# A state-space loop whose B*du product stays in PSUM for the scan

## The chip, the cores and the metric

One Trainium2 chip, all 8 cores. The time is that of one execution on the device, in microseconds, of the slowest core; each core works on its own part of the batch. The profile below is of one execution, taken on the slowest core.

## The reference, cut to what matters

The program is a four-layer network (token embedding, attention, mixtures of experts, a two-way LSTM in an expert layer, and others, each followed by a layer norm). The change touches one layer, a Mamba block that runs forward and backward over the sequence:

```
delta = softplus(dt @ dt_w + dt_b)
A     = -exp(A_log)
dA    = exp(delta[..., None] * A)
dBu   = delta[..., None] * Bm[:, :, None, :] * x[..., None]
h_t   = dA_t * h_{t-1} + dBu_t          # for every channel e and state n
y_t   = einsum('be,n', h_t, C_t)        # sum over the 16 states
y     = y + x * D_skip;  y = y * silu(z);  out = y @ out_w
```

There are 256 inner channels, 16 states, and 196 token columns on a core (sequences of 49 positions side by side).

## The kernel before

Channels lie on the 128 partitions, two halves (`k` = 0, 1); the two directions are `d` = 0 (forward) and 1 (backward). The 16 states are cut into four groups (`g`) of G = 4. A chunk is one `(d, g, k)`: 128 partitions by 4 x 196 = 784 columns; there are 16 chunks, and 8 groups of two chunks (both halves `k` share the B and C of a group). `TOK` is 196.

For each chunk the engines do this, coupled by semaphores alone:

- PE spreads B of the group over all partitions (`spread_b`, L808: four matmuls with a selector matrix) and likewise C (`spread_c`, L816).
- ACT makes the decays dA = exp(-A*delta) (L908, four instructions), two buffers deep, and copies the spread C of a group from PSUM to SBUF (L914, `cs`).
- DVE multiplies du = delta*x with the spread B in PSUM (`inputs`, L1008) and puts the product into SBUF (`db`, two buffers). Then it runs `tensor_tensor_scan` (L1031) over all 784 columns: state = dA*state + dBu, result `hs` in SBUF. It issues the product of chunk c+1 ahead of the scan of chunk c.
- POOL multiplies the states with C (L928, `hc = hs * cs`).
- PE sums the four states of `hc` into a PSUM bank of the chunk's half (`sum_states`, L829: four fp32 matmuls with the identity, eight in the profile since each is two there), accumulating over the four groups.

At the end of a direction DVE takes the sums (`keep`, L1015 for the forward one; L1017, L1019, L1020 for the backward one, which also adds both and applies the gate). The very last chunk's product with C is done by DVE (L1038). Then come the output projection (PE, L851), the residual (DVE, L1042) and a layer norm.

PSUM before: banks 0 and 1 hold B of the even groups, 4 and 5 B of the odd ones, 2 and 3 hold C, 6 and 7 hold the sums of k = 0 and k = 1. The order of PE in the loop over groups is: sums of chunk (i, 0), B of group i+2, sums of (i, 1), C of group i+2.

Of the kernel before, what the change touches and what calls it, by code (L numbers as in the profile page):

```python
# [11 lines left out]
ALU = mybir.AluOpType  # L12
# [718 lines left out]
def mamba(core):  # L731
# [7 lines left out]
    NG = S // G  # L739
# [13 lines left out]
    da = [[carve(G * TOK).rearrange("p (n x) -> p n x", n=G) for _ in range(2)] for _ in range(2)]  # L753
    db, hs, hc, cs = ([carve(G * TOK).rearrange("p (n x) -> p n x", n=G) for _ in range(2)] for _ in range(4))

    one_e, small, poly, corr = db[0], hs[0], hs[1], hc[0]
    vec = [core.vec(f"ss_vec{d}", 0, 46).rearrange("p (k v) -> p k v", k=K) for d in range(2)]
# [3 lines left out]
    with ExitStack() as ctx:  # L761
# [12 lines left out]
        s_b, s_c, s_ck, s_da, s_db, s_sc, s_hc, s_y, s_out, s_gated, s_y2 = (sem(n) for n in (  # L774
            "b_spread", "c_spread", "c_copied", "decay_ready", "input_ready", "scanned", "read_out", "y_mm", "y_kept", "gated", "out_mm"))
        two = lambda bank: ps[:, bank:bank + 2, 0:K * TOK]
# [6 lines left out]
        with nc.Block() as block:  # L783
            @block.tensor
            def _(pe):
# [17 lines left out]
                def spread_b(i):  # L803
                    d, g = groups[i]
                    if i >= 2:
                        pe.wait_ge(s_db, K * (i - 1))
                    for n in range(G):
                        mm = pe.matmul(ps[:, b_bank(i) + n // 2, (n % 2) * TOK:(n % 2 + 1) * TOK], sel[:, G * g + n, :], parts[:, d, :], start=True, stop=True)  # L808
                    mm.then_inc(s_b, 1)

                def spread_c(i):
                    d, g = groups[i]
                    if i:
                        pe.wait_ge(s_ck, i)
                    for n in range(G):
                        mm = pe.matmul(ps[:, 2 + n // 2, (n % 2) * TOK:(n % 2 + 1) * TOK], sel[:, S + G * g + n, :], parts[:, d, :], start=True, stop=True)  # L816
                    mm.then_inc(s_c, 1)

                def sum_states(i, k):
                    d, g = groups[i]  # L820
                    c = K * i + k
                    if g == 0 and d:
                        pe.wait_ge(s_out, k + 1)
                    if c == LAST:
                        pe.wait_ge(s_last_hc, 1)
                    else:
                        pe.wait_ge(s_hc, c + 1)
                    for n in range(G):
                        mm = pe.matmul(ps[:, 6 + k, 0:TOK], core.ident[:, :], hc[c % 2][:, n, :], start=(g == 0 and n == 0),  # L829
                                       stop=(g == NG - 1 and n == G - 1))  # L830
                    mm.then_inc(s_y, 1)
# [4 lines left out]
                spread_b(0)  # L836
                spread_c(0)
                pe.wait_ge(s_dl, 2)
                spread_b(1)
                spread_c(1)  # L840
# [15 lines left out]
            def _(act):  # L856
# [42 lines left out]
                next_part(slice(96, D), 2)  # L899
                act.wait_ge(s_neg, 3)  # L900
                for c, (d, g, k) in enumerate(chunks):
                    i = c // K
                    if g == 0 and k == 0:
                        act.wait_ge(s_dl, d + 1)
                    if c >= 2:
                        act.wait_ge(s_sc, c - 1)
                    for n in range(G):
                        act.activation(by_pos(da[d][c % 2][:, n, :])[:, :, body[d]], by_pos(delta[:, K * d + k, :])[:, :, body[d]], ACT.Exp,  # L908
                                       scale=neg_a[:, K * d + k, G * g + n:G * g + n + 1]).then_inc(s_da, 1)
                    if k == 0:  # L910
                        act.wait_ge(s_c, i + 1)
                        if i >= 2:
                            act.wait_ge(s_hc, K * (i - 1))
                        act.copy(pair(cs[i % 2]), two(2)).then_inc(s_ck, 1)  # L914
                n_act(act)

            @block.gpsimd
            def _(pool):
# [4 lines left out]
                for c in range(LAST):  # L923
                    pool.wait_ge(s_ck, c // K + 1)
                    pool.wait_ge(s_sc, c + 1)
# [5 lines left out]
            def _(dve):  # L931
# [68 lines left out]
                def inputs(c):  # L1000
# [4 lines left out]
                    if c >= 2:  # L1005
                        dve.wait_ge(s_sc, c - 1)
                    spread_b = two(b_bank(i)).rearrange("p b (n x) -> p b n x", n=2)
                    dve.tensor_tensor(db[c % 2].rearrange("p (b n) x -> p b n x", b=2), spread_b,  # L1008
                                      du[:, K * d + k, :].unsqueeze(1).unsqueeze(1).broadcast_to([D, 2, 2, TOK]), ALU.mult).then_inc(s_db, 1)

                def keep(d):
                    for k in range(K):
                        dve.wait_ge(s_y, K * NG * d + K * (NG - 1) + k + 1)
                        if d == 0:
                            dve.scalar_tensor_tensor(y[:, k, :], xc[:, k, :], vec[d][:, k, 6:7], ps[:, 6 + k, 0:TOK], ALU.mult, ALU.add).then_inc(s_out, 1)  # L1015
                        else:
                            step.link(dve.scalar_tensor_tensor(x[:, k, :], xc[:, K + k, :], vec[d][:, k, 6:7], ps[:, 6 + k, 0:TOK], ALU.mult, ALU.add))  # L1017
                            dve.wait_ge(s_out, k + 1)
# [17 lines left out]
                dve.wait_ge(s_ck, len(groups))  # L1036
                dve.wait_ge(s_y, LAST - 1)
# [1541 lines left out]
```

## Time and profile before

| what | value |
|---|---|
| times of three runs | 819.83, 816.56, 865.11 us; median 819.83 |
| profiled execution | 815.83 us, its span 812.9 us (slowest core, 6) |
| spans of the cores | 802.3 to 812.9 us |
| PE / DVE / ACT / POOL busy | 76% / 59% / 36% / 12% of the span |
| state-space layer | about 82 to 175 us of the span; its loop 109 to 172 |

In the rows, times are microseconds from the span's start; PE is the matmul part of TensorE, PEld its weight loads, DVE is VectorE, ACT ScalarE, POOL GpSimd. `region` is a large SBUF tile that holds most of the loop's buffers, `banks` is PSUM. A row of the timeline gives start, duration, engine, line, operation, output <- inputs, shapes, count, and in brackets the idle time of the engine ahead of it with what ended it.

### The profile page before, as it was taken

The page shows a single profiled execution, that of the slowest core. Times are in us where ns is not written, and L with a number is a line of the kernel's source. Part 1 is how long each engine was busy: PE and PEld are TensorE (multiplying, and loading weights), DVE is VectorE, ACT ScalarE, POOL GpSimd, SP SyncE. Part 2 cuts the span into 40 slices and gives each one's busy share as a digit, 9 for nine tenths or more (in the row PEclk, how much of TensorE's full clock was granted, in tenths as well). Part 3 has the DMA queues.
Part 4 walks back from the last instruction along what each step waited for, and adds up shares of the span by engine and source line. Part 5 has one row for each costly group of instructions (what it writes and reads, how often), then busy time and mean ns, then how long its engine had stood idle before and what let it go on. Part 6 is the DMA issues. An engine that isn't in the chain of part 4 may idle for free. (4 is left out here: it accounts for less than half of the span.)

```text
span 812.9 us, 20538 instructions; the slowest of 8 cores (802.3 to 812.9 us)
## 1 busy us (share of the span) xinstructions
PE 620.2 (76%) x8737; PEld 535.3 (66%) x8737; DVE 480.9 (59%) x1333; ACT 291.5 (36%) x810; POOL 94.5 (12%) x169
## 2 busy tenths in 40 slices
PE   4888445666688977777777777777896879798777
PEld 2677334555577867566666666666795469798766
DVE  1267699964765561567777777777413436365643
ACT  1223754512555857122222222222344333122243
POOL 0000034511133130000000000000000100820200
PEclk9969569859799999889999999999999789899899
DMA  8993000000104311910000000000692020685100
GB/s 253 333 348 128 1 0 1 1 0 1 72 1 175 105 37 70 321 70 4 3 4 3 4 4 3 4 3 4 199 335 114 0 97 15 187 291 165 34 1 5
DMA packets 13765, 69.02 MB, mean 85 GB/s; under 512 B 1520, under 2 KB 4970, under 8 KB 10474
## 3 DMA queue, kind: packets, MB, share of 16 engines
q1 hardware_dynamic: 13674, 67.72, 25.4%
q8 instruction: 68, 1.11, 0.6%
q14 instruction: 23, 0.19, 0.1%
HBM read 67.56 MB, written 0.15 MB: 83 GB/s over the span
## 5 line engine op out<-in xcount | busy, mean ns | idle before, releaser
L1589 PE MATMUL banks<-region,el_ht 128*32 128x256 f16 x6144 | 189.7, 277 | 60.5 <-DVE el_ht L1642 56.1
L1589 PEld LDWEIGHTS banks<-region,el_ht 128*32 128x32 f16 x6144 | 157.9, 98 | 92.4 <-DVE el_ht L1642 79.3
L1599 ACT ACTIVATE el_z<-el_z 128x96 f32<-128x96 f32 x96 | 27.2, 283 | 148.0 <-DVE el_z L1625 148.0
L2189 PE MATMUL banks<-h,region 128*128 128x196 f32 x320 | 60.2, 339 | 2.3 <-DMA region<-in_m_w 2.0
L2189 PEld LDWEIGHTS banks<-h,region 128*128 128x128 f32 x320 | 56.0, 197 | 3.3 <-DVE region L2250 2.2
L829 PE MATMUL banks<-region,ident 128*128 128x196 f32 x128 | 33.0, 417 | 24.7 <-POOL region L928 21.0
L1616 DVE STREAM_TRANSPOSE el_turned<-banks 128x256 f32<-128x256 f32 x96 | 43.3, 451 | 11.2 <-PE banks L1589 8.1
L1238 PE MATMUL banks<-region 128*128 128x196 f32 x256 | 46.3, 332 | 0.4 <-ACT region L1351 0.4
L829 PEld LDWEIGHTS banks<-region,ident 128*128 128x128 f32 x128 | 27.7, 241 | 28.2 <-POOL region L928 24.3
L1238 PEld LDWEIGHTS banks<-region 128*128 128x128 f32 x256 | 42.4, 190 | 1.8 <-issue 1.0
L1630 DVE SCALAR_TENSOR_TENSOR el_pair<-el_z 128x64 f32<-128x64 f32 x98 | 22.1, 226 | 34.7 <-ACT el_z L1599 33.6
L2250 DVE TENSOR_TENSOR region<-m_sg,banks 128x392 f32<-128x392 f32 x40 | 22.5, 562 | 32.4 <-ACT m_sg L2238 32.3
L2238 ACT ACTIVATE m_sg<-banks 128x392 f32<-128x392 f32 x40 | 19.9, 497 | 60.3 <-PE banks L2189 60.3
L1993 POOL MEMSET region<- 49x16 f32 x2 | 0.2, 122 | 335.9 <-POOLq L1697 335.9
L1031 DVE TENSOR_TENSOR_SCAN region<-region 128x784 f32<-128x784 f32 x16 | 38.9, 2435 | 0.0
L2198 PE MATMUL banks<-region 128*128 128x196 f32 x160 | 32.5, 342 | 6.0 <-DVE region L2259 6.0
L1604 ACT ACTIVATE el_tc<-el_z 128x32 f32<-128x32 f32 x98 | 22.5, 229 | 39.4 <-DVE el_z L1632 39.4
L1625 DVE SCALAR_TENSOR_TENSOR el_z<-el_z,wh_scale,region 128x128 f32<-128x128 f32 x96 | 33.8, 352 | 1.7
L908 ACT ACTIVATE region<-region,ss_neg_a 128x192 f32<-128x192 f32 x64 | 23.9, 445 | 26.4 <-DVE region L1031 24.5
L1351 ACT ACTIVATE region<-banks,wh_bias 128x196 f32<-128x196 f32 x64 | 30.0, 583 | 9.2 <-PE banks L1238 9.2
L2198 PEld LDWEIGHTS banks<-region 128*128 128x128 f32 x160 | 28.1, 197 | 6.9 <-DVE region L2259 6.9
L696 ACT ACTIVATE moe_hid<-banks,small 128x196 f32<-128x196 f32 x64 | 22.1, 424 | 28.6 <-PE banks L653 28.5
(411 smaller groups left out, 1131.9 us busy)
## 6 DMA issues: line engine op xcount, KB each, us to landing
region<-in_m_w SPq DMA_DIRECT2D x16, 960.0 KB, 12.7
region<-in_moe_w SPq DMA_DIRECT2D x4, 2048.0 KB, 24.4
region<-in_el_wi SPq DMA_DIRECT2D x8, 1024.0 KB, 5.0
region<-in_el_wh SPq DMA_DIRECT2D x4, 2048.0 KB, 31.3
region<-in_eb_w SPq DMA_DIRECT2D x4, 1920.0 KB, 18.6
region<-m_comb SPq DMA_DIRECT2D x16, 392.0 KB
region<-in_ef_w SPq DMA_DIRECT2D x4, 1024.0 KB, 9.0
region<-m_comb SPq DMA_DIRECT2D x16, 98.0 KB
```

Of the source, the lines that this page charges most:

```text
L829: mm = pe.matmul(ps[:, 6 + k, 0:TOK], core.ident[:, :], hc[c % 2][:, n, :], start=(g == 0 and n == 0), stop=(g == NG - 1 and n == G - 1))
L908: act.activation(by_pos(da[d][c % 2][:, n, :])[:, :, body[d]], by_pos(delta[:, K * d + k, :])[:, :, body[d]], ACT.Exp, scale=neg_a[:, K * ...
L1031: dve.tensor_tensor_scan(flow(flat(hs[c % 2]), d), flow(flat(da[d][c % 2]), d), flow(flat(db[c % 2]), d), 0.0, ALU.mult, ALU.add).then_inc ...
L1238: mm = pe.matmul(ps[:, z_bank(u), i * TOK:(i + 1) * TOK], halves(core.lx(d))[:, k, g * D:(g + 1) * D], xs[e % 2][:, k, :], start=(k == 0), ...
L1351: ins = act.activation(zx[:, d, :, at:at + BATCH].rearrange("p n b -> p b n"), by_pos(ps[:, z_bank(u), i * TOK:(i + 1) * TOK]), ACT.Identi ...
L1589: mm = pe.matmul(ps[32 * j:32 * j + 32, d, 0:WIDE], ht[d][:, k, 32 * e:32 * e + 32], parts[:, d, k, e, j, w, :, :], start=(n == 0 and w == ...
L1599: act.activation(z[d][:, INNER], take(INNER), ACT.Tanh, scale=0.5).then_inc(s_gate[d], 1)
L1604: act.activation(tc[d][:, :], z[d][:, COLS:COLS + G1], ACT.Tanh, scale=2.0 ** -(t + 1)).then_inc(s_tc[d], 1)
L1616: dve.transpose(turned[d][:, :], ps[:, d, 0:WIDE]).then_inc(s_turned[d], 1)
L1625: dve.scalar_tensor_tensor(z[d][:, 0:COLS], z[d][:, 0:COLS], unscale, zx[:, d, at(t, d), :], ALU.mult, ALU.add).then_inc(s_z[d], 1)
L2189: mm = pe.matmul(ps[:, bank(p) + j, i * TOK:(i + 1) * TOK], w[:, j, u * D:(u + 1) * D], h[:, :], start=True, stop=True)
L2198: mm = pe.matmul(ps[:, 6, 0:TOK], core.m64(g % M64_SLOTS)[1][:, u, :], hu[:, at:at + TOK], start=False, stop=(p == PAIRS - 1 and i == 1))
```

## The change

- The product of B and du is written to PSUM (`db` is now banks 4-5 and 6-7, 784 adjacent columns of each pair), and the scan reads it there.
- B of a group has one place only, banks 0-1. It is spread once the product of the group before's second chunk is done, in the order sums of (i-1, 0), B of group i+1, first half of C of group i+1, sums of (i-1, 1), second half of C.
- C has one bank (2), filled with two of its four states at a time; ACT copies each half by itself (`keep_c`, 392 columns), the next group's two copies right after the exponentials of the group's second chunk. POOL waits for both.
- Both sums stand in one bank (3), so `keep` waits for both before it reads either; `keep(0)` is moved ahead of the scan of the second backward chunk, and PE waits for both of its instructions before the first backward sum.
- A temporary of the softplus (`one_e`) moves to the buffer `cs[1]`.

```diff
-    db, hs, hc, cs = ([carve(G * TOK)... for _ in range(2)] for _ in range(4))
+    hs, hc, cs = ([carve(G * TOK)... for _ in range(2)] for _ in range(3))
...
-        b_bank = lambda i: 4 * (i % 2)
+        db = [flat(ps[:, b:b + 2, :])[:, 0:G * TOK] for b in (4, 6)]
+        SUMS = 3
...
                 def spread_b(i):
-                    if i >= 2:
-                        pe.wait_ge(s_db, K * (i - 1))
+                    if i:
+                        pe.wait_ge(s_db, K * i)
-                        mm = pe.matmul(ps[:, b_bank(i) + n // 2, ...
+                        mm = pe.matmul(ps[:, n // 2, ...
-                def spread_c(i):
-                    if i:
-                        pe.wait_ge(s_ck, i)
-                    for n in range(G):
-                        mm = pe.matmul(ps[:, 2 + n // 2, ...
+                def spread_c(i, half):
+                    if i or half:
+                        pe.wait_ge(s_ck, 2 * i + half)
+                    for n in range(HG):
+                        mm = pe.matmul(ps[:, 2, n * TOK:(n + 1) * TOK], ...
                 def sum_states(i, k):
-                    if g == 0 and d:
-                        pe.wait_ge(s_out, k + 1)
+                    if g == 0 and d and k == 0:
+                        pe.wait_ge(s_out, K)
-                        mm = pe.matmul(ps[:, 6 + k, 0:TOK], ...
+                        mm = pe.matmul(ps[:, SUMS, k * TOK:(k + 1) * TOK], ...
-                for i in range(len(groups)):
-                    more = i + 2 < len(groups)
-                    sum_states(i, 0)
+                for i in range(len(groups) + 1):
+                    more = i + 1 < len(groups)
+                    if i:
+                        sum_states(i - 1, 0)
                     if more:
-                        spread_b(i + 2)
-                    sum_states(i, 1)
+                        spread_b(i + 1)
+                        spread_c(i + 1, 0)
+                    if i:
+                        sum_states(i - 1, 1)
                     if more:
-                        spread_c(i + 2)
+                        spread_c(i + 1, 1)
...
+                def keep_c(i, half):
+                    act.wait_ge(s_c, 2 * i + half + 1)
+                    if i >= 2 and half == 0:
+                        act.wait_ge(s_hc, K * (i - 1))
+                    act.copy(flat(cs[i % 2][:, HG * half:HG * half + HG, :]), ps[:, 2, 0:HG * TOK]).then_inc(s_ck, 1)
-                    if k == 0:
-                        act.wait_ge(s_c, i + 1)
-                        if i >= 2:
-                            act.wait_ge(s_hc, K * (i - 1))
-                        act.copy(pair(cs[i % 2]), two(2)).then_inc(s_ck, 1)
+                    if c == 0:
+                        keep_c(0, 0)
+                        keep_c(0, 1)
+                    if k == K - 1 and i + 1 < len(groups):
+                        keep_c(i + 1, 0)
+                        keep_c(i + 1, 1)
...
                 def keep(d):
+                    dve.wait_ge(s_y, K * NG * (d + 1))
                     for k in range(K):
-                        dve.wait_ge(s_y, K * NG * d + K * (NG - 1) + k + 1)
...
                     if c + 1 < len(chunks):
                         inputs(c + 1)
+                    if d and g == 0 and k == K - 1:
+                        keep(0)
                     ...
-                    dve.tensor_tensor_scan(flow(flat(hs[c % 2]), d), flow(flat(da[d][c % 2]), d), flow(flat(db[c % 2]), d), 0.0,
+                    dve.tensor_tensor_scan(flow(flat(hs[c % 2]), d), flow(flat(da[d][c % 2]), d), flow(db[c % 2], d), 0.0,
-                    if d and g == 0 and k == K - 1:
-                        keep(0)
```

## Rows read from the trace of the kernel before

**Rows 1.** The page: head line and the busy times of the engines.

```profile
span 812.9 us, 20538 instructions; the slowest of 8 cores (802.3 to 812.9 us)
...
PE 620.2 (76%) x8737; PEld 535.3 (66%) x8737; DVE 480.9 (59%) x1333; ACT 291.5 (36%) x810; POOL 94.5 (12%) x169
```

**Rows 2.** Stretches: length, busy time per engine, granted PE clock, DMA share, GB/s.

```profile
118.00:145.00 27.00, 13.69 (x87) 11.43 (x84) 25.71 (x15) 13.24 (x32) 13.26 (x8) 1.00 0.00 1
...
175.00:190.00 15.00, 9.17 (x37) 7.36 (x37) 8.28 (x13) 4.80 (x13) 0.12 (x1) 0.77 0.00 0
190.00:225.00 35.00, 24.73 (x184) 20.89 (x185) 20.60 (x44) 12.82 (x26) 6.24 (x11) 0.80 0.12 42
```

**Rows 3.** Timeline, all engines, one chunk of the steady loop.

```profile
120.11 0.97 DVE L1008 TENSOR_TENSOR region<-banks,region 128x784 f32<-128x784 f32 x1
120.11 1.85 POOL L928 TENSOR_TENSOR region<-region 128x784 f32<-128x784 f32 x1 [1.78 <-PE banks L829]
121.00 2.61 DVE L1031 TENSOR_TENSOR_SCAN region<-region 128x784 f32<-128x784 f32 x1
...
122.02 1.59 PE L829 MATMUL banks<-region,ident 128*128 128x196 f32 x8 [1.70 <-POOL region L928]
123.28 0.43 PEld L808 LDWEIGHTS banks<-ss_parts,ss_sel 128*128 128x128 bf16 x4
...
123.64 1.49 ACT L908 ACTIVATE region<-region,ss_neg_a 128x192 f32<-128x192 f32 x4 [1.44 <-DVE region L1031]
123.74 0.97 DVE L1008 TENSOR_TENSOR region<-banks,region 128x784 f32<-128x784 f32 x1
```

**Rows 4.** Timeline, DVE, the first scan, before POOL's first h*C product.

```profile
110.92 1.78 DVE L1031 TENSOR_TENSOR_SCAN region<-region 128x784 f32<-128x784 f32 x1
```

**Rows 5.** Timeline, the chunk in which POOL has more lead.

```profile
141.88 1.85 POOL L928 TENSOR_TENSOR region<-region 128x784 f32<-128x784 f32 x1 [1.78 <-PE banks L829]
142.23 0.97 DVE L1008 TENSOR_TENSOR region<-banks,region 128x784 f32<-128x784 f32 x1 [0.49 <-DVE region L1031]
143.12 2.24 DVE L1031 TENSOR_TENSOR_SCAN region<-region 128x784 f32<-128x784 f32 x1
```

**Rows 6.** Timeline, the softplus of the second direction beside POOL's first product.

```profile
105.63 1.26 POOL L922 TENSOR_TENSOR region<-region 128x392 f32<-128x392 f32 x1 [61.10 <-DVE region L980]
...
106.05 1.26 DVE L977 SCALAR_TENSOR_TENSOR region<-region 128x392 f32<-128x392 f32 x1
...
107.34 0.57 DVE L968 TENSOR_TENSOR region<-region 128x392 f32<-128x392 f32 x1
```

**Rows 7.** Groups by shape, DVE, 78 to 180: count, busy us, mean ns, idle before.

```profile
L265 DVE TENSOR_TENSOR ln_newton<-ln_square 128x196 f32<-128x196 f32 x2 | 0.7, 362 | 5.6 <-ACT ln_square L277 5.6
...
L1042 DVE TENSOR_TENSOR res<-banks,h 128x196 f32<-128x196 f32 x1 | 0.4, 362 | 0.7 <-PE banks L851 0.7
```

**Rows 8.** Timeline, DVE: products of chunks 2 and 15, twelve between them.

```profile
112.83 0.97 DVE L1008 TENSOR_TENSOR region<-banks,region 128x784 f32<-128x784 f32 x1
...
160.03 0.97 DVE L1008 TENSOR_TENSOR region<-banks,region 128x784 f32<-128x784 f32 x1
```

**Rows 9.** Timeline, ACT: copies out of PSUM of 392 and 784 columns.

```profile
84.21 0.49 ACT L858 COPY region<-banks 128x392 f32<-128x392 f32 x1 [4.10 <-PE banks L788]
...
128.67 0.79 ACT L914 COPY region<-banks 128x784 f32<-128x784 f32 x1
```

**Rows 10.** Timeline, keep(0) on DVE and the sums behind it.

```profile
145.29 0.72 DVE L1015 SCALAR_TENSOR_TENSOR ss_y<-region,small,banks 128x196 f32<-128x196 f32 x2
...
145.73 2.46 PEld L829 LDWEIGHTS banks<-region,ident 128*128 128x128 f32 x8 [3.88 <-DVE ss_y L1015]
```

**Rows 11.** Timeline, the end of the loop.

```profile
160.92 4.28 DVE L1031 TENSOR_TENSOR_SCAN region<-region 128x784 f32<-128x784 f32 x2
...
163.66 3.18 POOL L928 TENSOR_TENSOR region<-region 128x784 f32<-128x784 f32 x1 [1.78 <-issue]
...
166.89 5.59 PE L829 MATMUL banks<-region,ident 128*128 128x196 f32 x16 [2.22 <-POOL region L928]
169.98 0.42 DVE L1017 SCALAR_TENSOR_TENSOR region<-region,small,banks 128x196 f32<-128x196 f32 x1 [2.31 <-PE banks L829]
```

More of the change, by code:

```diff
@@ L753, in mamba @@
     da = [[carve(G * TOK).rearrange("p (n x) -> p n x", n=G) for _ in range(2)] for _ in range(2)]
-    db, hs, hc, cs = ([carve(G * TOK).rearrange("p (n x) -> p n x", n=G) for _ in range(2)] for _ in range(4))
-    one_e, small, poly, corr = db[0], hs[0], hs[1], hc[0]
+    hs, hc, cs = ([carve(G * TOK).rearrange("p (n x) -> p n x", n=G) for _ in range(2)] for _ in range(3))
+    one_e, small, poly, corr = cs[1], hs[0], hs[1], hc[0]
     vec = [core.vec(f"ss_vec{d}", 0, 46).rearrange("p (k v) -> p k v", k=K) for d in range(2)]
@@ L804, in spread_b @@
                     d, g = groups[i]
-                    if i >= 2:
-                        pe.wait_ge(s_db, K * (i - 1))
+                    if i:
+                        pe.wait_ge(s_db, K * i)
                     for n in range(G):
-                        mm = pe.matmul(ps[:, b_bank(i) + n // 2, (n % 2) * TOK:(n % 2 + 1) * TOK], sel[:, G * g + n, :], parts[:, d, :], start=True, stop=True)
+                        mm = pe.matmul(ps[:, n // 2, (n % 2) * TOK:(n % 2 + 1) * TOK], sel[:, G * g + n, :], parts[:, d, :], start=True, stop=True)
                     mm.then_inc(s_b, 1)
-                def spread_c(i):
+                def spread_c(i, half):
                     d, g = groups[i]
-                    if i:
-                        pe.wait_ge(s_ck, i)
-                    for n in range(G):
-                        mm = pe.matmul(ps[:, 2 + n // 2, (n % 2) * TOK:(n % 2 + 1) * TOK], sel[:, S + G * g + n, :], parts[:, d, :], start=True, stop=True)
+                    if i or half:
+                        pe.wait_ge(s_ck, 2 * i + half)
+                    for n in range(HG):
+                        mm = pe.matmul(ps[:, 2, n * TOK:(n + 1) * TOK], sel[:, S + G * g + HG * half + n, :], parts[:, d, :], start=True, stop=True)
                     mm.then_inc(s_c, 1)
@@ L828, in sum_states @@
                     for n in range(G):
-                        mm = pe.matmul(ps[:, 6 + k, 0:TOK], core.ident[:, :], hc[c % 2][:, n, :], start=(g == 0 and n == 0),
-                                       stop=(g == NG - 1 and n == G - 1))
+                        mm = pe.matmul(ps[:, SUMS, k * TOK:(k + 1) * TOK], core.ident[:, :], hc[c % 2][:, n, :], start=(g == 0 and n == 0 and k == 0),
+                                       stop=(g == NG - 1 and n == G - 1 and k == K - 1), skip_group_check=True)
                     mm.then_inc(s_y, 1)
@@ L836, in _ @@
                 spread_b(0)
[L837 to L840, printed above, removed]
-                for i in range(len(groups)):
-                    more = i + 2 < len(groups)
-                    sum_states(i, 0)
+                spread_c(0, 0)
+                spread_c(0, 1)
+                for i in range(len(groups) + 1):
+                    more = i + 1 < len(groups)
+                    if i:
+                        sum_states(i - 1, 0)
                     if more:
-                        spread_b(i + 2)
-                    sum_states(i, 1)
+                        spread_b(i + 1)
+                        spread_c(i + 1, 0)
+                    if i:
+                        sum_states(i - 1, 1)
                     if more:
-                        spread_c(i + 2)
+                        spread_c(i + 1, 1)
                 for k in range(K):
@@ L923, in _ @@
                 for c in range(LAST):
-                    pool.wait_ge(s_ck, c // K + 1)
+                    pool.wait_ge(s_ck, 2 * (c // K) + 2)
                     pool.wait_ge(s_sc, c + 1)
@@ L1006, in inputs @@
                         dve.wait_ge(s_sc, c - 1)
-                    spread_b = two(b_bank(i)).rearrange("p b (n x) -> p b n x", n=2)
-                    dve.tensor_tensor(db[c % 2].rearrange("p (b n) x -> p b n x", b=2), spread_b,
+                    spread_b = two(0).rearrange("p b (n x) -> p b n x", n=2)
+                    dve.tensor_tensor(db[c % 2].rearrange("p (b n x) -> p b n x", b=2, n=2), spread_b,
                                       du[:, K * d + k, :].unsqueeze(1).unsqueeze(1).broadcast_to([D, 2, 2, TOK]), ALU.mult).then_inc(s_db, 1)
                 def keep(d):
+                    dve.wait_ge(s_y, K * NG * (d + 1))
                     for k in range(K):
-                        dve.wait_ge(s_y, K * NG * d + K * (NG - 1) + k + 1)
+                        summed = ps[:, SUMS, k * TOK:(k + 1) * TOK]
                         if d == 0:
-                            dve.scalar_tensor_tensor(y[:, k, :], xc[:, k, :], vec[d][:, k, 6:7], ps[:, 6 + k, 0:TOK], ALU.mult, ALU.add).then_inc(s_out, 1)
+                            dve.scalar_tensor_tensor(y[:, k, :], xc[:, k, :], vec[d][:, k, 6:7], summed, ALU.mult, ALU.add).then_inc(s_out, 1)
                         else:
-                            step.link(dve.scalar_tensor_tensor(x[:, k, :], xc[:, K + k, :], vec[d][:, k, 6:7], ps[:, 6 + k, 0:TOK], ALU.mult, ALU.add))
+                            step.link(dve.scalar_tensor_tensor(x[:, k, :], xc[:, K + k, :], vec[d][:, k, 6:7], summed, ALU.mult, ALU.add))
                             dve.wait_ge(s_out, k + 1)
```

3 lines of the change are left out of this document (2 added, 1 removed).

## The prediction, made before the changed kernel was run

> **What bounds the kernel now.** I read four views in this order. The page's summary [rows 1] says that no engine is busy throughout (PE 76%, DVE 59% of the span), so an average decides nothing; the stage has to be read by itself. The engine totals of the stage by stretch [rows 2] show DVE busy 25.71 of 27.00 us from 118 to 145, with POOL at 13.26, ACT at 13.24 and PE at 13.69: the loop over chunks is carried by DVE. The timeline of one chunk [rows 3] shows why. A chunk is one B*du product (0.97 us, the next instruction starts 0.89 us later) and one scan (2.60 us), and from one product to the next it is 3.63 us. The scan has no wait in front of it, yet it is longer than the first scan, which has the same 128x784 shape and takes 1.78 us [rows 4]. The difference is POOL. In rows 3 the POOL product h*C starts as the scan before it ends (120.11) and ends at 121.96; the scan starts at 121.00 and ends at 123.61, 1.65 us after POOL's end. Where POOL has more of a lead, the scan is shorter and again ends that much after POOL: POOL's end is 143.73, the scan's 145.36 [rows 5]; two more chunks, the next ones, go the same way. So scan and POOL product exclude each other; the "busy" DVE sits 0.8 us of each scan. The B*du product, which reads one operand from PSUM, does not take part in this: it runs beside POOL in rows 3 and stays at 0.97. A DVE instruction with its operands in SBUF does: 1.26 us beside POOL's first du product, and the next instruction of its size is 0.57 once POOL is done [rows 6]. The loop's period is therefore POOL 1.85 + the rest of the scan 1.65 + 0.13 to release POOL = 3.63, and a shorter DVE or POOL instruction alone would hardly show elsewhere.
>
> **The change, part by part.**
>
> *Scan reads B*du from PSUM.* Now only the decays and the result are in SBUF, the operand pattern of the B*du product. If what frees the product frees the scan, the period becomes DVE's own: 0.89 + 1.78 + 0.13 (scan end 123.61 to next product 123.74) = 2.80 us. The scan from PSUM is not in the trace. Its bounds are 1.65 (what it took after POOL's end, [rows 3]) and 2.60 (nothing is freed, [rows 3]); I take 1.78 of the lone scan [rows 4], because a DVE row of 196 columns is 0.36 us with an operand in PSUM and 0.36 without [rows 7].
>
> The Trainium skill, page "Perfetto Trace Analysis", section "Optimizing Scalar/DVE Operations", puts the data access of DVE at about 60 ns on SBUF and 125 ns on PSUM. By that the scan would grow by 65 ns, an estimate of 1.0 us over 16 chunks, and the gain below would be 12.5 instead of 13.5. The equal rows of 196 columns [rows 7] speak against it.
>
> *The product writes PSUM.* No DVE row of before writes PSUM. Bounds: 0.90 (nothing but the pitch, a small gain), and 1.78 (twice the time per element, as the lone scan of the same shape takes [rows 4]); I take the unchanged 0.97, pitch 0.89, because reading PSUM costs it nothing. Beyond 2.80 the excess counts for each chunk.
>
> Steady part: product 2 starts at 112.83 and product 15 at 160.03 [rows 8]: 13 periods of 3.63, 47.20 us. With 2.80 they take 36.4: **-10.8 us**.
>
> *Are other engines fast enough for 2.80?* I count from the end of an odd chunk's scan as zero, at the granted clock of 1.00, the 2.4 GHz level. POOL starts at 0.13 and ends at 1.98: 1.85 of 2.80, it fits. PE takes its eight sums from 2.03 (matmuls 1.59, and the next weights load 1.27 after the first, 122.02 to 123.28), then the second half of C (about 0.25) and ends at 3.75 [rows 3]. ACT copies that half (0.49 us for 392 columns, [rows 9]) by 4.25 and runs four exponentials (1.49) until 5.75. Scan of the chunk after next needs them at 2 x 2.80 + 0.13 + 0.89 = 6.62: 0.9 us to spare. ACT stands blocked behind that copy with its exponentials queued, so this is the new close wait. It issues two copies of 0.49 in place of one of 0.79 per group, in all 2 x 1.49 + 2 x 0.49 = 3.96 of the 5.60 us of a group. B has now one buffer: it is spread after the product of the group's last chunk has read it (1.10) and lands at 1.6; it is wanted at 2.93, 1.3 us to spare. PE in a group: 2 x 1.27 + 2 x 0.43 plus ends, 3.5 of 5.6 us. At the low clock the weight loads of one such sum take 2.46 [rows 10]; two sums and two spreads then take about 6.4 of the group's time, period 3.2, and PE would be the bound. From 118 to 145 the clock is 1.00 [rows 2] with PE waiting 1.70 us before each chunk's sums [rows 3]; the new waits are shorter, so I take it to stay high. In the first chunks it is low: the sum of chunk 0 starts at 114.74 and B for group 2 follows at about 117.5, and exponentials of chunk 4 come at about 122.1, when its scan is due. I charge **+0.2 us**, bounds 0 and 1.5 (one more sum at the low clock, 2.46 - 1.27, and its queue).
>
> *keep(0) ahead of scan 9.* Two DVE instructions, 0.72 us together [rows 10], now stand in the DVE queue before the scan, with a wait for both sums of group 3. The last of those ends about 0.8 after scan 8 began to free things, ahead of DVE's product at 1.1, so the wait itself costs nothing. Queued behind it are scan 9 and all that follows. In before the same two instructions stood behind the scan and POOL's period hid them: POOL starts at 141.88 [rows 5] and three more times 3.62 to 3.64 us apart, right across the keep. Now nothing hides them: **+0.8 us**. In return PE's sum of chunk 8 no longer holds up its weight load by 3.88 us [rows 10].
>
> *The end of the loop.* Scan 14 loses its wait: the last two take 4.28 [rows 11], of which the lone one is 1.78, so 2.50 becomes 1.78: **-0.7**. POOL's last product takes 3.18 because scan 15 is in its way, and PE starts the last sums at 166.89, 3.47 after scan 14 ended (163.42). Now it is 0.13 + 1.85 + 0.05 = 2.03: **-1.4**. The DVE product of chunk 15 ends at about 2.9 and is not late for its sum (3.3). The last 16 sums take 5.59 at the low clock [rows 11]; at the high one 2 x 1.27 + 0.3 = 2.9. Before them PE had waited 2.22 with no spreads between; now these waits are about 1.2 (2.80 - 1.59), shorter than the 1.70 through which the clock held. I take the high clock: **-2.7**, other bound 0. *keep(1)* waits for both sums, so the three instructions of the first half (169.98 to about 171.19) no longer run beside PE: **+1.2 us**.
>
> The aliases, the semaphore counts and POOL's doubled count cost no instruction. SP's queue is untouched: no transfer is issued in the stage.
>
> **Sum:** -10.8 - 0.7 - 1.4 - 2.7 + 0.2 + 0.8 + 1.2 = -13.4, say -13.5. The profiled execution took 815.83 us (span 812.9 and 2.9 around it), so 802.3. The median of the three runs is 819.83, another run 816.56. A change of 13.5 from the median gives 806.3; I forecast 804, between them. What a measurement of this kernel can tell from no change is about 2%, 16.4 us, and this stays inside it.
>
> **The rivals.**
>
> *A, as worked out*, 799.5 to 809.5 with the terms' bounds (no high clock at the end +2.7, a bad start +1.3). Chance 0.71.
>
> *B, the clock stays high beyond the loop as well.* From 175 to 190 it is 0.77 and from 190 to 225 0.80 [rows 2], with PE busy 9.17 and 24.73 us: 0.23 x 9.17 = 2.1 and 0.20 x 24.73 = 4.9 us of PE time, of which perhaps 3 in all lie on the path. Against it: the layer norm's chain leaves PE idle as before, whatever the loop did. A gain of 16.5, thus 799 to 803. Chance 0.14.
>
> *C, the product is slowed by writing PSUM.* Reading and writing PSUM at twice the time per element gives a pitch of 1.71 and a period of 3.62: the steady gain is gone, end terms -0.7 - 1.4 against +0.2 + 0.8 + 1.2 leave zero: 816 to 819. Only the 0.97 with a PSUM operand speaks against it. Chance 0.07.
>
> *D, the scan keeps excluding POOL*, because it depends on the kind of instruction and not on where its operands are. Then the period stays 3.63, keep(0) is hidden again, and keep(1) and the start cost 1.4: 817 to 821. The Trainium skill, page "SBUF — State Buffer", section "SBUF: two separate sides", lets a DVE instruction with two SBUF inputs lock against GpSimd; by that rule the changed scan is free. The product beside POOL [rows 3] agrees. Chance 0.05.
>
> *E, slower: the scan is slow out of PSUM.* Its place is each of 16 scans. Up to 2.61 us it eats the gain (2.61 + 0.89 + 0.13 = 3.63); beyond that each 0.1 us costs 1.6. At twice the present 1.78 the period is 4.58: 13 x 0.95 = 12.4 and 2 for the two keeps, 832. For it: no scan with a PSUM operand is in the trace. Against: the scan anyway takes twice as long per element as the product (1.78 against 0.89 us of pitch), and the product keeps its faster pace while reading PSUM. Chance 0.03.
>
> **How the numbers follow.** The likeliest is A, 804. A and B together hold 0.85; with a scan or product somewhat dearer than I took, up to 0.2 us a chunk or 2.6 in all, they reach from 798 to 812, and that is the range. C, D and E, 0.15, are left out. Faster by over 2% is most of B and little of A: 0.16. Slower by over 2% is E: 0.03. Within 2%: 0.81.
>
> **What would show it.** Right: scans of about 1.78 us throughout while POOL runs beside them, products still 0.97 and 2.8 us apart, the granted clock at 1.00 from about 118 to the end of the sums, an end of the stage some 13 us earlier, and POOL no longer 3.18 at the last. C shows as products near 1.8, D as scans that end 1.65 after POOL, E as long scans with POOL idle. A period between 2.8 and 3.6 with DVE idle before scans would mean that the C copy on ACT is late (its wait for PE), or PE at the low clock. A gain in the stage that the later stages give back would show in the stretches after 190.

## The result

| | before | changed |
|---|---|---|
| median of the runs | 818.69 us (4 runs, 816.56 to 865.11) | 806.28 us (4 runs, 805.54 to 806.72) |
| mean without the run of 865.11 | 817.98 us (3 runs) | 806.45 us |
| ratio of the changed kernel to the one before | | 0.9859, 95% interval 0.9836 to 0.9882 |
| profiled execution, its span | 815.83, 812.9 us | 805.54, 803.4 us |
| first product to residual, mean of 8 cores | 64.6 us | 52.1 us |
| residual to the start of the LSTM part, mean | 154.7 us | 156.0 us |
| scan, median of a core | 2.60 us | 1.78 us |
| B*du product, median | 0.975 us | 0.983 us |

By the means the time fell by 11.5 us (1.4%). That is less than 2%, and the interval shows that it is more than nothing. The forecast was 804 in a range of 798 to 812, within 2%. "First product to residual" is the time from the start of the first B*du product (L1008, now L1019) to that of the residual addition (L1042, now L1054), read on each core; it is the part that the change touches. "Residual to the start of the LSTM part" ends with DVE's first transposition of LSTM gates. In some executions half of the cores run at a lower granted clock and the time is longer (the 865.11 above is taken for one), and in the third run of the changed kernel, the fill by POOL and all experiments from the split last sum on most do, so there the stage times of the cores are compared and whole times and ratios are not relied upon.

The timeline of the changed kernel, slowest core (7), one chunk of the steady loop, answers to [rows 3]:

```profile
125.59 0.98 DVE L1019 TENSOR_TENSOR banks<-banks,region 128x784 f32<-128x784 f32 x1
125.59 1.84 POOL L939 TENSOR_TENSOR region<-region 128x784 f32<-128x784 f32 x1 [0.95 <-DVE region L1045]
126.48 1.78 DVE L1045 TENSOR_TENSOR_SCAN region<-region,banks 128x784 f32<-128x784 f32 x1
126.62 0.28 PEld L810 LDWEIGHTS banks<-ss_parts,ss_sel 128*128 128x128 bf16 x4 [0.65 <-DVE banks L1019]
...
127.48 1.59 PE L831 MATMUL banks<-region,ident 128*128 128x196 f32 x8 [0.18 <-POOL region L939]
...
128.39 0.98 DVE L1019 TENSOR_TENSOR banks<-banks,region 128x784 f32<-128x784 f32 x1
...
129.28 0.49 ACT L909 COPY region<-banks 128x392 f32<-128x392 f32 x1 [1.28 <-PE banks L818]
129.67 2.92 ACT L918 ACTIVATE region<-region,ss_neg_a 128x192 f32<-128x192 f32 x8
```

POOL's product runs from 125.59 to 127.43, the scan starts at 126.48 in the middle of it and still takes 1.78, the time of the lone scan [rows 4]. From product to product it is 2.80 us. B comes to PE 0.65 us after it could have (it waits for the product), the second copy of C waits 1.28 us for PE and the exponentials stand behind it, as foreseen; the first four of them end near 131.1, the scan that needs them starts at 132.08.

The stretches of the changed kernel, core 7 (columns as in [rows 2]: length; busy us and count of PE, PEld, DVE, ACT and POOL; granted clock; DMA share; GB/s):

```profile
122.00:149.00 27.00, 18.28 (x110) 14.67 (x109) 25.33 (x21) 17.68 (x48) 16.61 (x9) 1.00 0.00 1
149.00:160.00 11.00, 6.42 (x33) 4.91 (x31) 7.86 (x11) 1.42 (x5) 3.68 (x2) 1.00 0.00 1
160.00:175.00 15.00, 9.46 (x37) 7.87 (x37) 7.97 (x13) 4.33 (x12) 0.13 (x1) 0.77 0.00 0
175.00:210.00 35.00, 23.83 (x175) 20.09 (x176) 21.03 (x45) 12.37 (x24) 6.18 (x10) 0.76 0.11 34
```

The clock is 1.00 to the end of the loop. DVE is as busy as before (25.33 of 27.00 us), but now with its own work. Behind the loop the clock is no better: 0.77 where it was 0.77, and 0.76 where it was 0.80 [rows 2], which is of another core.

The places where the loop is not regular, and its end, which answer to [rows 5], [rows 10] and [rows 11]:

```profile
119.59 0.98 DVE L1019 TENSOR_TENSOR banks<-banks,region 128x784 f32<-128x784 f32 x1
...
120.87 1.79 DVE L1045 TENSOR_TENSOR_SCAN region<-region,banks 128x784 f32<-128x784 f32 x1 [0.29 <-ACT region L918]
...
134.35 0.98 DVE L1019 TENSOR_TENSOR banks<-banks,region 128x784 f32<-128x784 f32 x1 [0.49 <-DVE region L1045]
...
135.25 0.74 DVE L1027 SCALAR_TENSOR_TENSOR ss_y<-region,small,banks 128x196 f32<-128x196 f32 x2
...
149.91 3.46 DVE L1045 TENSOR_TENSOR_SCAN region<-region,banks 128x784 f32<-128x784 f32 x2
...
151.82 1.84 POOL L939 TENSOR_TENSOR region<-region 128x784 f32<-128x784 f32 x1 [0.96 <-DVE region L1045]
153.40 1.09 DVE L1050 TENSOR_TENSOR region<-region 128x784 f32<-128x784 f32 x1
...
153.72 2.92 PE L831 MATMUL banks<-region,ident 128*128 128x196 f32 x16 [1.21 <-POOL region L939]
156.75 0.42 DVE L1029 SCALAR_TENSOR_TENSOR region<-region,small,banks 128x196 f32<-128x196 f32 x1 [2.25 <-PE banks L831]
```

### The profile page after: what moved, and what is told of

The parts are those of the page before. It is cut to its first block and busy times, and to the rows that moved or that the text cites. A ratio compares the mean times of both kernels' runs of the same rounds, so it can differ in the third digit from the quotient of the medians.

```text
span 803.3 us, 20545 instructions; the slowest of 8 cores (792.0 to 803.4 us)
## 1 busy us (share of the span) xinstructions
PE 618.1 (77%) x8737; PEld 529.7 (66%) x8737; DVE 469.3 (58%) x1333; ACT 292.5 (36%) x818; POOL 93.3 (12%) x169
## 5 line engine op out<-in xcount | busy, mean ns | idle before, releaser
L831 PE MATMUL banks<-region,ident 128*128 128x196 f32 x128 | 26.9, 357 | 10.5 <-POOL region L939 9.3
L1494 DVE SCALAR_TENSOR_TENSOR region<-region,wh_scale 128x768 f16<-128x768 f32 (+1 forms) x32 | 22.6, 747 | 16.5 <-ACT region L1373 16.5
L831 PEld LDWEIGHTS banks<-region,ident 128*128 128x128 f32 x128 | 22.3, 202 | 13.8 <-POOL region L939 12.4
L939 POOL TENSOR_TENSOR region<-region 128x784 f32<-128x784 f32 x15 | 27.7, 1846 | 17.4 <-DVE region L1045 13.8
```

Source lines behind the costliest of these rows:

```text
L831: mm = pe.matmul(ps[:, SUMS, k * TOK:(k + 1) * TOK], core.ident[:, :], hc[c % 2][:, n, :], start=(g == 0 and n == 0 and k == 0), stop=(g = ...
L939: pool.tensor_tensor(flat(hc[c % 2]), flat(hs[c % 2]), flat(cs[c // K % 2]), ALU.mult).then_inc(s_hc, 1)
L1494: ins = dve.scalar_tensor_tensor(core.wh_parts(c)[:, x, 1, :], core.wh(c)[:, x, :], scale(s), core.wh_parts(c)[:, x, 0, :], ALU.mult, ALU. ...
```

## The experiments

The stage figures are means of the eight cores of the profiled execution, unless cores are named: A is first product to residual, B is residual to LSTM part. Before: A 64.6, B 154.7. Changed: A 52.1, B 156.0.

**The changed kernel again.** No edit.

> The changed kernel again, as the measure for the other three runs. Period from product to product 2.80 us, stage (first product to residual) 52.2 us, ratio to the kernel before 0.984 to 0.988.

A 52.1, B 156.2, ratio 0.9861 (0.9825 to 0.9897). Period 2.80, as expected. The third time:

> The changed kernel once more, beside the next two, since the chip of the last set disturbed many runs. Ratio to the kernel before 0.984 to 0.988, first product to residual 52.2, residual to LSTM 156.1 us.

A 52.1, B 156.1, ratio 0.9801 (0.9747 to 0.9855). The stage figures repeat; the ratio lies outside the expected 0.984 to 0.988, though the kernel is the same.

**The scan reads SBUF again.**

```diff
-        db = [flat(ps[:, b:b + 2, :])[:, 0:G * TOK] for b in (4, 6)]
+        db = [carve(G * TOK) for _ in range(2)]
```

> The changed kernel with one thing undone: the B*du product goes to SBUF and the scan reads it there; the single B, the two halves of C, the shared bank of the sums and the place of keep(0) stay. My theory (the scan and POOL's product exclude each other when both inputs of the scan lie in SBUF): scans 2.60 us, period 3.63, nearly the whole gain gone; keep(0) is hidden again and keep(1) costs 1.2, so the time is 0 to 3 us above the kernel before. Rival (the new order of PE and ACT makes the gain): the period stays at 2.8 to 3.0 and the time within 2 us of the changed kernel. Rival 2 (writing the product to PSUM costs something that PSUM reading by the scan covers): products get shorter than 0.98 by more than 0.02.

Timeline of the slowest core, one chunk:

```profile
124.77 1.85 POOL L939 TENSOR_TENSOR region<-region 128x784 f32<-128x784 f32 x1 [1.78 <-PE banks L831]
124.77 0.97 DVE L1019 TENSOR_TENSOR region<-banks,region 128x784 f32<-128x784 f32 x1
125.66 2.60 DVE L1045 TENSOR_TENSOR_SCAN region<-region 128x784 f32<-128x784 f32 x1
```

Scans are 2.60 again, A is 65.8, the ratio 1.0027 (0.9983 to 1.0071). The place of one operand is the whole gain; the rest of the change by itself costs 1.16 us of A (65.78 - 64.62). keep(1) accounts for it: from the end of the last sums to the residual it is 3.13 us here and in the changed kernel, and 1.94 in the kernel before. B is 156.3, 1.5 more than before, though the loop is as slow as before; that counts below. The product takes 0.975 here and 0.983 in the changed kernel, so that writing PSUM costs 8 ns. Both rivals fall.

**POOL multiplies a quarter**, in the kernel before; y leaves out three of four states of all chunks but the last.

```diff
+                dve.memset(flat(hc[1]), 0.0)
...
-                    pool.tensor_tensor(flat(hc[c % 2]), flat(hs[c % 2]), flat(cs[c // K % 2]), ALU.mult).then_inc(s_hc, 1)
+                    pool.tensor_tensor(hc[c % 2][:, 0, :], hs[c % 2][:, 0, :], cs[c // K % 2][:, 0, :], ALU.mult).then_inc(s_hc, 1)
```

> The kernel before, where POOL multiplies one of the four states of a chunk with C instead of four; the other three states of hc keep old values, so the sums leave out three quarters of y (chunk 15, done on DVE, is whole). The scan still has both inputs in SBUF. My theory (POOL's product is what lengthens the scan): POOL's product is about 0.6 us, ends before the scan begins, the scans fall to 1.78 and the period to 2.80, with no change of place of any operand; the loop is 10 to 11 us shorter. Rival (the scan is slow because its input db in SBUF was just written, or because of two SBUF inputs by themselves, POOL or not): scans stay at 2.4 to 2.6 and the time stays.

```profile
121.83 0.97 DVE L1009 TENSOR_TENSOR region<-banks,region 128x784 f32<-128x784 f32 x1
121.83 0.60 POOL L928 TENSOR_TENSOR region<-region 128x196 f32<-128x196 f32 x1 [2.20 <-DVE region L1032]
...
122.72 1.78 DVE L1032 TENSOR_TENSOR_SCAN region<-region 128x784 f32<-128x784 f32 x1
...
124.64 0.98 DVE L1009 TENSOR_TENSOR region<-banks,region 128x784 f32<-128x784 f32 x1
```

These are rows of its slowest core (4). With both inputs in SBUF the scan is 1.78 as soon as POOL is done ahead of it (122.43 against 122.72), and the period is 2.81. A is 51.1 (13.6 less than before; 50.2 on five cores, 52.3 to 52.6 on the other three), the ratio 0.983 (0.977 to 0.989). B is 154.2 to 154.6 on six cores and 158.2 and 158.6 on two. So the 0.82 us in each scan was the wait for POOL and nothing else. Together with the run before it this settles the cause from both sides: take POOL's work away, or one operand, and the same wait is gone.

**POOL fills instead of multiplying**, in the kernel before; y leaves out the states of all chunks but the last.

```diff
-                    pool.tensor_tensor(flat(hc[c % 2]), flat(hs[c % 2]), flat(cs[c // K % 2]), ALU.mult).then_inc(s_hc, 1)
+                    pool.memset(flat(hc[c % 2]), 0.5).then_inc(s_hc, 1)
```

> The kernel before, where POOL fills hc (784 columns) with a constant in place of multiplying states and C, so it writes SBUF and reads none; y then lacks the states (chunk 15 apart). The scan has both inputs in SBUF. Theory 1 (what collides is reading SBUF): scans 1.78 us although POOL's memset lies in front of and beside them. Theory 2 (any POOL instruction on SBUF excludes the scan): the scan ends 1.65 us after the memset's end whenever the memset ends after the scan's start; it shows only if the memset is longer than 0.9 us.

The fill takes 0.75 us and, in all chunks but one, ends before the scan starts; A is 50.0 and the scans are 1.78 in the median. That alone would fit both theories. But scan 15 has no product ahead of it, so the last fill falls in the middle of it, on every core. Core 6:

```profile
149.46 3.46 DVE L1031 TENSOR_TENSOR_SCAN region<-region 128x784 f32<-128x784 f32 x2
151.35 0.75 POOL L928 MEMSET region<- 128x784 f32 x1 [2.05 <-DVE region L1031]
```

The second of these scans runs from 151.16 to 152.92, 1.77 us with both inputs in SBUF, and the fill from 151.35 to 152.10, 0.75 us like the others. Neither waits for the other. At the same place in the kernel before, POOL's product took 3.18 us and ended 1.63 us after the scan [rows 11]. So theory 1 holds in this case: a POOL instruction that only writes SBUF and starts behind the scan does not exclude it. A fill that starts ahead of a scan and reaches into it did not occur.

**keep(0) behind the scan.**

```diff
-                    if d and g == 0 and k == K - 1:
-                        keep(0)
                     dve.wait_ge(s_db, c + 1)
                     ...
                                            ALU.mult, ALU.add).then_inc(s_sc, 1)
+                    if d and g == 0 and k == K - 1:
+                        keep(0)
```

> The changed kernel with keep(0) behind the scan of the second backward chunk, where it stood before. My step said that its place ahead of the scan costs 0.8 us in the open. If DVE simply carries it, the place does not matter: same 0.7 to 0.8 us on DVE wherever it stands, time within 0.5 us. Rival (the place was chosen for PE): behind the scan it holds back the sums of chunk 8 by 1.8 us more, B for group 6 comes 1 to 2 us late behind it, DVE waits for it and the time is 1 to 2 us longer.

Slowest core:

```profile
138.54 0.72 DVE L1027 SCALAR_TENSOR_TENSOR ss_y<-region,small,banks 128x196 f32<-128x196 f32 x2
...
139.31 2.24 PEld L831 LDWEIGHTS banks<-region,ident 128*128 128x128 f32 x8 [3.08 <-DVE ss_y L1027]
```

A is 52.8, 0.7 us more than in the changed kernel and between the two expectations. PE's weight load stands 3.08 us, not 1.41, and the sums then run at the low clock: 2.24 for the weight loads of eight. But B is 155.1 to 155.3 on six cores (154.6 and 158.6 on the others) where it was 156.2 on most, so that the median of A + B is 208.1 against 208.4. The place ahead of the scan saves 0.7 us of A and nothing that shows further on; the ratio, 0.9871 (0.9833 to 0.9909) against 0.9861, shows none either.

**The last sum in a bank of its own.**

```diff
+                        if c == LAST:
+                            mm = pe.matmul(ps[:, 1, 0:TOK], core.ident[:, :], hc[c % 2][:, n, :], start=(n == 0), stop=(n == G - 1))
+                        else: ...
-                    dve.wait_ge(s_y, K * NG * (d + 1))
+                    dve.wait_ge(s_y, K * NG * (d + 1) - d)
...
+                            if k == K - 1:
+                                dve.wait_ge(s_y, LAST + 1)
+                                step.link(dve.tensor_tensor(y[:, k, :], y[:, k, :], ps[:, 1, 0:TOK], ALU.add))
```

> The changed kernel, but the sum of the very last chunk goes to bank 1 by itself, so that keep(1) can take the half k = 0 and the part of k = 1 while PE still sums; after the last sum DVE has one addition and the gate left (0.36 each) in place of six instructions. My step said that waiting for both sums costs 1.2 us. Expected: from the end of the last sums to the residual 1.2 to 1.6 us less, first product to residual 50.6 to 51.0 us instead of 52.2. Second question, the stretch from the residual to the LSTM part, 154.7 us in the kernel before, 156.1 in the changed one, 156.3 with the slow loop but the new keep(1): if PE's wait in keep(1) is what lets its clock fall at another time, it goes back to about 154.7 here; rival (the stretch depends on chance or on anything else): it stays at 156.

A is 51.2, 0.9 less and not 1.2 to 1.6. The DVE rows of core 1 say why: seven instructions in a row from the end of chunk 14's sums on now set the end, and PE's last sums, done 0.75 us before the addition that reads them, do not.

```profile
156.09 0.42 DVE L1032 SCALAR_TENSOR_TENSOR region<-region,small,banks 128x196 f32<-128x196 f32 x1 [0.92 <-PE banks L834]
...
158.06 0.36 DVE L1037 TENSOR_TENSOR ss_y<-ss_y,banks 128x196 f32<-128x196 f32 x1
158.45 0.36 DVE L1038 TENSOR_TENSOR ss_y<-ss_y,region 128x196 f32<-128x196 f32 x1
```

B is 156.8 (156.2 to 157.7) and not 154.7, so that PE's wait in keep(1) is not what made B longer. That theory falls. Ratio 0.9854 (0.9829 to 0.9879).

**Fillers on PE**, matmuls whose results nobody reads.

```diff
+                def warm(n):
+                    for _ in range(n):
+                        pe.matmul(ps[:, 5, 0:TOK], core.ident[:, :], gate[:, 0, :], start=True, stop=True)
+                warm(3)
                 for k in range(K):
                     ...
+                    if k == 0:
+                        warm(1)
                 mm.then_inc(s_y2, 1)
                 n_pe(pe)
+                warm(7)
```

> The changed kernel with 11 matmuls more on PE whose results nobody reads: 3 behind the last sums, 1 between the two output products, 7 behind the layer norm's second product, each about 0.33 us at the high clock. Rival B of the prediction (the clock can stay high beyond the loop): the eight matmuls that open the next stage take 1.6 instead of 2.97 us, the next eight 1.6 instead of 2.2, and the stretch from residual to LSTM is 2 to 3 us shorter than 156.1. Rival (the clock there does not follow what PE did in this gap, or the fillers come in the way): the openers stay at 2.97 and the stretch stays or grows by up to 1 us.

PE of the changed kernel first (core 7), from the layer norm's last matmul on, then of this one (core 4), from the seven fillers on:

```profile
161.21 0.60 PE L259 MATMUL banks<-ln_square,mean_w 128*128 128x196 f32 x2 [0.42 <-ACT ln_square L273]
164.53 2.97 PE L1136 MATMUL banks<-h,region 128*128 128x196 f32 x8 [2.72 <-POOL ef_qt L1409]
167.30 2.20 PE L1143 MATMUL banks<-region 128*128 128x196 f32 x8
...
177.92 4.55 PE L1168 MATMUL banks<-region 128*128 128x196 f32 x16 [3.04 <-DVE region L1459]
```

```profile
161.39 2.48 PE L854 MATMUL banks<-region,ident 128*128 128x196 f32 x14
164.33 1.58 PE L1143 MATMUL banks<-h,region 128*128 128x196 f32 x8 [0.46 <-POOL ef_qt L1416]
166.08 1.59 PE L1150 MATMUL banks<-region 128*128 128x196 f32 x8 [0.17 <-ACT region L1304]
...
176.10 5.56 PE L1175 MATMUL banks<-region 128*128 128x196 f32 x16 [3.04 <-DVE region L1466]
```

The openers run as expected (1.58 for 2.97, 1.59 for 2.20), and the sixteen matmuls behind the next wait of 3.04 us start 1.6 us earlier counted from the layer norm, but take 1.0 us more. The clock was kept up at one place and the low stretch fell on another. B is 155.9 for 156.0, and that mean hides a core: on seven it is 156.0 to 157.4, on core 2 it is 152.1, and there the sixteen run at the high clock throughout:

```profile
175.26 2.89 PE L1175 MATMUL banks<-region 128*128 128x196 f32 x16 [3.04 <-DVE region L1466]
```

A second run of the same kernel:

> The eleven fillers alone, a second time. The openers of the next stage take 1.6 us, but the stretch from residual to LSTM is again 156.1, because the sixteen matmuls ten microseconds later run wholly at the low clock (5.56 us, in the changed kernel 4.55): no gain, ratio 0.984 to 0.988. If the fillers help on a quiet chip, the ratio is under 0.983.

The openers and the sixteen (5.56 or 5.57 on all cores) are as expected. B is 156.0 to 156.3 on six cores, 157.1 and 157.9 on two, the mean 156.5. The ratio of the first run is 0.9701 (0.9669 to 0.9733), which by itself reads as faster, but its runs of the kernel before took 827.7 us and more; the second has no ratio. The stages A and B show no gain.

**Only the seven fillers behind the layer norm.** `warm(3)` and `warm(1)` taken out.

> Only the 7 matmuls behind the layer norm's second product, none of the other four. If that last gap of 2.7 us alone lets the clock fall, the openers take 1.6 us as with all eleven. If the clock has been let down by the gaps before (1.4, 0.5, 0.5, 0.4 us), the fillers run slow (0.7 us each for a pair), delay the openers by up to 2 us and gain nothing.

On core 3:

```profile
163.08 1.02 PE L259 MATMUL banks<-ln_square,mean_w 128*128 128x196 f32 x2 [0.42 <-ACT ln_square L273]
163.89 3.78 PE L854 MATMUL banks<-region,ident 128*128 128x196 f32 x14
168.13 1.58 PE L1140 MATMUL banks<-h,region 128*128 128x196 f32 x8 [0.46 <-POOL ef_qt L1413]
```

The fillers take 3.78 us and not 2.48: the clock was already down at the layer norm's matmul (1.02 for 0.60). The openers are fast (1.58) but start 6.5 us after the residual (161.64 to 168.13), 1.7 later than with all eleven. B is 156.1, A 52.25: no gain, the second of the two expectations. Ratio 0.9881 (0.9836 to 0.9925).

**Split and fillers together.**

> Both of the last two together. If they are independent: 1.4 us from the last sums and 2 to 3 from the clock, 3.5 to 4.5 us below the changed kernel, ratio to the kernel before about 0.981. If the gain of the split in the stretch behind is the same clock effect: about 1.5 us less than the sum of the two.

> The split of the last sum with the eleven fillers, a second time. First product to residual 51.2 us, residual to LSTM 153.6 us on most cores as on the cores of the first time; together 3.5 us below the changed kernel, ratio to the kernel before 0.980 to 0.983. If the first time was chance, the stretch is 156 and the gain 1 us.

A 51.2 both times, B 154.2 and 153.9; on 13 of the 16 cores it is 153.5 to 153.8. Against the changed kernel, run three times, the mean of A + B is 2.8 to 3.2 us shorter. The first expectation, 3.5 to 4.5 us, is missed in the mean; the second, 3.5, holds on those 13 cores and not in the mean. The ratio of the first is 0.9728 with an interval of 0.9653 to 0.9804, of the second there is none. That it beats the changed kernel as a whole is not shown, though the stretches say so. PE of core 3, first time:

```profile
175.24 4.57 PE L1181 MATMUL banks<-region 128*128 128x196 f32 x16 [3.04 <-DVE region L1472]
```

In all four runs with eleven fillers the sixteen matmuls start 16.6 us after the residual, and how much of them runs at the low clock goes with B: 2.89 us on the one core with B 152.1, 4.57 on 15 cores of the split, with B 153.5 to 153.8 on 13 of them, and 5.56 on the other 15 cores of the fillers alone and on one core of the split, with B 156.0 or more on all 16. So the 2 us that the fillers gain with the split are those of the clock at the sixteen and what follows. Why it is low for less of them when the loop ends 0.9 us earlier stays open, and since each of the two kernels has a core that goes the other way, it is nothing to count on.

## Why the prediction was right, and where it was not

*What bounds the loop.* Right, and shown from both sides by the scan put back into SBUF and by the quarter product. Rival D (the kind of instruction excludes) is out: the same scan runs free beside POOL. So are C and E: products of 0.983 and scans of 1.777 us. The Trainium skill, page "Perfetto Trace Analysis", section "Optimizing Scalar/DVE Operations", puts DVE's data access at about 60 ns on SBUF and 125 on PSUM; by that the scan would have taken 1.84 us, an estimate. It measured 1.777, against 1.780 with both inputs in SBUF (the quarter product), so the measurement decides against the 65 ns here.

*The steady part, the start and keep(0).* Foreseen 37.4 us from product 2 to product 15 (36.4 + 0.2 + 0.8), measured 37.83 (111.19 to 149.02). The start costs 0.40 and not 0.2: product 6 comes 3.20 us after product 5, 119.59 to 122.79, since scan 4 between them waits 0.29 us for its exponentials. keep(0) costs 0.66 for 0.8. The step that I had missed is 0.36 at product 10, 134.35, which comes 3.16 after product 9: DVE idles 0.49 us there. The same 0.49 stands in [rows 5], where the scan behind it was shorter by as much (2.24 for 2.60) and POOL's period hid it; I read that row for the scan alone and costed nothing. What the wait is, the trace doesn't say.

*The end.* Scans 14 and 15 together 3.46 for 4.28, -0.8 (foreseen -0.7). The last sums start 2.0 us after scan 14 (153.72), as foreseen; but in the kernel before, scan 14 ended at 163.52 (160.92 + 2.60) and not at 163.42, so this term is -1.3 and not -1.4. The high clock came, 2.92 for 5.59, -2.7. But that was the term of the slowest core alone: five of eight cores in the kernel before have A of 64.2 us, 1.1 less than it, because part of their last sums ran fast (4.50 us for the sixteen on core 7, 5.59 on core 6). The mean gain of A is 12.5 us, on the slowest cores 13.0, where 13.4 was foreseen. keep(1): +1.19 from the last sum to the residual (1.94 to 3.13), foreseen +1.2.

*What no step had: part is given back.* B is 1.3 us longer, and it goes with the clock, as the instructions are the same. In the kernel before the sixteen matmuls take 2.89 us on core 7,

```profile
177.19 2.95 PE L1124 MATMUL banks<-h,region 128*128 128x196 f32 x8 [2.75 <-POOL ef_qt L1397]
179.94 2.82 PE L1131 MATMUL banks<-region 128*128 128x196 f32 x8
...
191.48 2.89 PE L1156 MATMUL banks<-region 128*128 128x196 f32 x16 [1.66 <-DVE region L1447]
```

in the changed one 4.55, on the same core, while the second group of openers is faster (2.20 for 2.82). The low stretch has moved behind them. It is 2.89 on five cores of the kernel before, those with B 154.3; on its other three (155.2 to 155.8) and on all cores of the changed kernel it is 4.57 or just under. The rest of the difference comes later: over the 50 us behind the residual the granted clock is 0.80 on all cores before and 0.76 on the six cores of the changed kernel with B 156.2 to 156.3; on its two others it is 0.80 and B is 155.2 and 155.3.

The faster loop is not what did it. With the scan put back into SBUF the loop is slow and B is 156.2 to 156.3 on six cores; with the quarter product in the kernel before the loop is fast and B is 154.2 to 154.6 on six cores. So B got longer with the rest of the change, the new order and the new end. The wait in keep(1) alone is not it (the split last sum), keep(0) behind the scan takes 1 us of it away on most cores, and no run isolates it further. Rival B, that the clock stays high beyond the loop, had a chance of 0.14 and the opposite came; the prediction names a gain that later stages give back among its signs, but has no term for it. That the time still lies within the range is in part the width of the range: 806.3 is 2.3 us above the forecast, and against 13.5 foreseen 11.5 were gained. Rival A's bounds, 799.5 to 809.5, are wider than its two named terms (+2.7 and +1.3) make them: from 804 these reach to 808.

By the means of the cores, the time ahead of the first product changed by -0.7 us, the LSTM part by +0.2. The rest, from the end of the LSTM part on, is 240 us that vary by 10 between cores of one execution (235 to 245); its mean of +1.1 us can't be read as an effect. -12.5 + 1.3 leaves -11.2; the ratio says -11.5.

## What to carry to other kernels

An engine without gaps is not a bound engine: compare the duration of its instructions with a lone one of the same shape, and look at which engine's end its end follows by a constant. A wait hidden inside an instruction can be taken out by moving one operand of one instruction to PSUM, even if that means giving up double buffers elsewhere, as long as the new waits have room in the shorter period; small costs that stood under the old period (0.49, 0.66 us) then come into the open, so list the idle rows of before and not the waits of the change alone. And a change to a stage can move the low clock to another place in the next one, here by 1 to 2 us either way, so measure both stretches on all cores, and don't take a mean for them.

## What the runs showed of the hardware

- A scan of 128x784 fp32 takes 1.78 us with both inputs in SBUF when POOL's product is done ahead of it, 1.78 with one input in PSUM and POOL's product beside it, and 2.60 with both in SBUF behind a POOL product that ends 0.96 us after its start. That POOL product takes 1.85 in either case; one that starts while a scan with both inputs in SBUF runs takes 3.18. A POOL fill of 784 columns that starts in such a scan takes 0.75 as ever, and the scan 1.77.
- A DVE product of 784 columns that reads and writes PSUM takes 0.983 us, one that reads PSUM and writes SBUF 0.975.
- Two scans with no product and no wait between them take 3.46 us, thus 1.68 for the first; with the wait for its end the next instruction starts 1.91 after it. By these two, waiting for the scan with B*du double buffered costs some 0.23 us in each chunk, an estimate; a third buffer was not tried.
- Eleven matmuls whose results nobody reads, put into the gaps, keep PE's clock at its 2.4 GHz level over the layer norm (the next eight matmuls 1.58 us instead of 2.97). With only the seven behind the norm the clock has fallen before them: they take 3.78 us instead of 2.48, and the eight behind them 1.58.
- The same sixteen matmuls take 2.89, 4.57 or 5.56 us, on different cores of one execution of one kernel too, as the low clock falls on them.
